# Graph attention layer: the last row block loaded in smaller pieces, its sums taken bank by bank, the flag on GpSimd

## The edit

Five things change. The last row block is loaded one chunk at a time, and its last chunk in two pieces of 512 columns (before, only chunks 6 and 7 came alone); TensorE waits for each piece where it first turns it. In the last row block TensorE signals after each of the six banks; ScalarE copies that bank, and VectorE adds and scales that bank's tiles at once. The last row block's chain on VectorE is shorter: a predicated copy in place of a multiply and an add, x lowered by 1 in advance on GpSimd, max and add in one instruction, and 6 instructions for the reciprocal square root in place of 12. The look over `seen` takes two instructions fewer on VectorE and one more is in `extremes`. The flag is worked out by GpSimd behind its reduction of the bounds, no longer by VectorE behind the output. The diff, without the lines that stay as they are between changes:

```diff
...
         adj_loaded = [[sem(f"adj_loaded{m}{half}") for half in range(2)] for m in range(CH // 2)]
-        end_loaded = [[sem(f"end_loaded{c}{half}") for half in range(2)] for c in range(4)]
+        alone_loaded = [[sem(f"alone_loaded{c}{half}") for half in range(2)] for c in range(CH + 3)]
         seen_made = sem("seen_made")
...
-        def alone_at(s, c):
-            return c if s == 0 and c < 2 else c - CH + 4 if s == S - 1 and c >= CH - 2 else None
-        def loaded(eng, s, c):
-            m = c // 2
-            for half in range(2):
-                if alone_at(s, c) is None:
-                    eng.wait_ge(adj_loaded[m][half], (s + (m > 0)) * 16)
-                else:
-                    eng.wait_ge(end_loaded[alone_at(s, c)][half], 16)
+        def pieces(s):
+            if s == S - 1:
+                return [(D * c, D) for c in range(CH - 1)] + [(ND - D, D // 2), (ND - D // 2, D // 2)]
+            if s == 0:
+                return [(0, D), (D, D)] + [(2 * D * m, 2 * D) for m in range(1, CH // 2)]
+            return [(2 * D * m, 2 * D) for m in range(CH // 2)]
+        def landing(s, d0, half):
+            if s == S - 1:
+                return alone_loaded[2 + d0 // D + (d0 % D > 0)][half], 16
+            if s == 0 and d0 < 2 * D:
+                return alone_loaded[d0 // D][half], 16
+            m = d0 // (2 * D)
+            return adj_loaded[m][half], (s + (m > 0)) * 16
+        def loaded(eng, s, d):
+            if any(d == d0 for d0, _ in pieces(s)):
+                for half in range(2):
+                    eng.wait_ge(*landing(s, d, half))
...
-        def seed(link, v, r):
+        def seed(link, v, r, magic=0x5F3759DF):
...
             link(nc.vector.tensor_scalar(r.bitcast(I32), v.bitcast(I32), 1, None, ALU.logical_shift_right))
-            return nc.vector.tensor_scalar(r.bitcast(I32), r.bitcast(I32), -1.0, float(0x5F3759DF), ALU.mult, ALU.add)
+            return nc.vector.tensor_scalar(r.bitcast(I32), r.bitcast(I32), -1.0, float(magic), ALU.mult, ALU.add)
...
-            def load(s, c, chunks):
+            def load(s, d0, doubles):
                 if s:
-                    pool.wait_ge(turned_done, ((s - 1) * CH + c + chunks) * D)
-                    pool.wait_ge(seen_made, ((s - 1) * CH + c + chunks) * D + 1)
-                left = COLS * (c % 2)
+                    pool.wait_ge(turned_done, (s - 1) * ND + d0 + doubles)
+                    pool.wait_ge(seen_made, ((s - 1) * ND + (d0 + doubles + D - 1) // D * D) + 1)
+                m, left, w = d0 // (2 * D), 2 * P * (d0 % (2 * D)), 2 * P * doubles
                 for half in range(2):
-                    made = end_loaded[alone_at(s, c)][half] if chunks == 1 else adj_loaded[c // 2][half]
-                    nc.gpsimd.dma_start(marks4[:, c // 2, HALF * half:HALF * half + HALF, left:left + COLS * chunks],
-                                        adj_halves[s, half, :, :, COLS * c:COLS * (c + chunks)]).then_inc(made, 16)
+                    nc.gpsimd.dma_start(marks4[:, m, HALF * half:HALF * half + HALF, left:left + w],
+                                        adj_halves[s, half, :, :, 2 * P * d0:2 * P * d0 + w]) \
+                        .then_inc(landing(s, d0, half)[0], 16)
             pool.wait_ge(w_loaded, 32)
-            for c in range(2):
-                load(0, c, 1)
-            for c in range(2, CH, 2):
-                load(0, c, 2)
+            for d0, doubles in pieces(0):
+                load(0, d0, doubles)
...
                         sum_of_squares()
+                    if s == S - 1 and c == 7:
+                        pool.wait_ge(x_loaded, 16)
+                        rows = block_rows(s)
+                        nc.gpsimd.tensor_scalar(rows, rows, -1.0, None, ALU.add).then_inc(x_lowered, 1)
                     if s and c == 0:
...
                         normed(nc.gpsimd).then_inc(out_ready, 1)
-                    if s + 1 < S and alone_at(s + 1, c) is not None:
-                        load(s + 1, c, 1)
-                    elif s + 1 < S and c % 2:
-                        load(s + 1, c - 1, 2)
+                    for d0, doubles in pieces(s + 1) if s + 1 < S else ():
+                        if (d0 + doubles - 1) // D == c:
+                            load(s + 1, d0, doubles)
...
             nc.gpsimd.partition_all_reduce(bounds[:], bound[:], P, RMAX).then_inc(bounds_ready, 1)
+            pool.wait_ge(bounds_ready, 1)
+            link(nc.gpsimd.tensor_tensor(beyond[:, 0:1], bounds[:, 0:1], bounds[:, 1:2], ALU.add))
+            link(nc.gpsimd.tensor_scalar(beyond[:, 0:1], beyond[:, 0:1], LIMITS[0], None, ALU.is_le))
+            for limit, n, test in ((LIMITS[1], 2, ALU.is_le), (LIMITS[2], 2, ALU.is_ge), (LIMITS[3], 3, ALU.is_le),
+                                   (0.5, 4, ALU.is_le)):
+                link(nc.gpsimd.tensor_scalar(beyond[:, 1:2], bounds[:, n:n + 1], limit, None, test))
+                link(nc.gpsimd.tensor_tensor(beyond[:, 0:1], beyond[:, 0:1], beyond[:, 1:2], ALU.mult))
+            nc.gpsimd.tensor_scalar(flag[:], beyond[:, 0:1], 0.0, None, ALU.is_equal).then_inc(flag_ready, 1)
...
                 one(s, s % 2, s == 0, s == S - 1)
-            take_sums(S - 1)
-            exp_below(S - 1)
+            act.wait_ge(agg_ready, S - 1)
+            for kind in range(2):
+                for b, (k0, k1) in enumerate(SPANS):
+                    act.wait_ge(bank_done, AB * kind + b + 1)
+                    copy(raw[:, kind, k0:k1], acc[:, AB * kind + b, 0:GC * (k1 - k0)].rearrange("p (k c) -> p k c", c=GC)) \
+                        .then_inc(bank_out, 1)
+            act.wait_ge(last_below, 1)
+            nc.scalar.activation(below, below, ACT.Exp).then_inc(last_exp, 1)
...
                 link(nc.vector.tensor_copy(bound[:, 0:1], stat[:]))
-                nc.vector.tensor_scalar(bound[:, 1:2], bound[:, 1:2], -1.0, None, ALU.mult).then_inc(bound_ready, 1)
+                link(nc.vector.tensor_scalar(bound[:, 1:2], bound[:, 1:2], -1.0, None, ALU.mult))
+                nc.vector.tensor_tensor(bound[:, 3:4], bound[:, 0:1], bound[:, 3:4], ALU.max).then_inc(bound_ready, 1)
...
                 dve.wait_ge(seen_made, n + 1)
-                left = COLS // 4 * (c % 2)
-                both = seen[:].rearrange("p (t w) -> p t w", t=2)
-                nc.vector.tensor_tensor(both, both, marks32[:, c // 2, 2 * i:2 * i + 2, left:left + COLS // 4], ALU.bitwise_or) \
+                left, tiles, w = COLS // 4 * (c % 2), slice(2 * i, 2 * i + 2), COLS // 4
+                if n // D == S * CH - 1:
+                    w //= 2
+                    left, tiles = left + w * (i // 2), slice(HALF * (i % 2), HALF * (i % 2) + HALF)
+                both = seen[:].rearrange("p (t w) -> p t w", w=w)
+                nc.vector.tensor_tensor(both, both, marks32[:, c // 2, tiles, left:left + w], ALU.bitwise_or) \
                     .then_inc(seen_made, 1)
...
                     link(nc.vector.tensor_tensor(seen[:, 0:left], seen[:, 0:left], seen[:, left:2 * left], ALU.bitwise_or))
-                link(nc.vector.tensor_scalar(odd[:], seen[:, 0:left].bitcast(U8), -EDGE / 2, None, ALU.add))
-                link(nc.vector.tensor_tensor(odd[:], odd[:], odd[:], ALU.mult))
-                link(nc.vector.tensor_scalar(odd[:], odd[:], EDGE ** 2 / 4, None, ALU.is_equal))
-                link(nc.vector.tensor_reduce(bound[:, 4:5], odd[:], AX_X, ALU.min))
-                nc.vector.tensor_scalar(bound[:, 4:5], bound[:, 4:5], -1.0, None, ALU.mult).then_inc(bound_ready, 1)
+                link(nc.vector.scalar_tensor_tensor(odd[:], seen[:, 0:left].bitcast(U8), -EDGE, seen[:, 0:left].bitcast(U8),
+                                                    ALU.add, ALU.mult))
+                nc.vector.tensor_reduce(bound[:, 4:5], odd[:], AX_X, ALU.max, apply_absolute_value=True) \
+                    .then_inc(bound_ready, 1)
...
-            dve.wait_ge(high_free, S * AB + AB)
-            dve.wait_ge(low_free, S * AB + AB)
             dve.wait_ge(hsum_ready, 1)
             dve.wait_ge(ab_ready, 1)
-            link(aggregate(nc.vector, link, S - 1))
+            dve.wait_ge(dev_free, (S - 1) * 16)
+            for kind in range(2):
+                for b, (k0, k1) in enumerate(SPANS):
+                    dve.wait_ge(bank_out, AB * kind + b + 1)
+                    tiles = slice(k0, k1)
+                    link(nc.vector.tensor_tensor(sums[:, kind, tiles], raw[:, kind, tiles, 0:F1], raw[:, kind, tiles, F1:GC], ALU.add))
+                    link(nc.vector.tensor_tensor(sums[:, kind, tiles], sums[:, kind, tiles],
+                                                 ab[:, kind, (S - 1) * T + k0:(S - 1) * T + k1].to_broadcast([P, k1 - k0, F1]),
+                                                 ALU.mult))
+            link(nc.vector.tensor_tensor(sums[:, 0], sums[:, 0], sums[:, 1], ALU.add))
+            link(nc.vector.tensor_scalar(alone, sums[:, 0, :, F:F1], 0.0, None, ALU.is_le))
```

(46 more changed lines are left out.)

## The computation

```python
h = x @ W                                   # x 8192x64, W 64x64
f1, f2 = h @ a[:64, 0], h @ a[64:, 0]
e = leaky_relu(f1[:, None] + f2[None, :], 0.01)
e = where(adj > 0, e, -1e12)                # adj 8192x8192 int32, 0 or 1
h_prime = softmax(e, axis=1) @ h
y = x + elu(h_prime)
out = (y - mean(y)) / sqrt(var(y) + 1e-5)   # over the 64 features
```

## The kernel as it stood

| what | before |
|---|---|
| time, median of 3 runs | 698.31 us (696.58 to 698.4) |
| profiled execution: its time, its span | 698.27 us, 696.5 us |
| TensorE matmul busy | 622.5 us (89%) |
| VectorE busy | 590.2 us (85%) |
| ScalarE busy | 568.6 us (82%) |
| GpSimd busy | 262.8 us (38%) |
| queue of the `adj` loads, share of 16 DMA engines | 96.0% |
| longest group | ScalarE L496, 538.7 us |

### One profiled run, no edit

The page is one execution under the profiler, slowest core; times in us unless marked ns, Lnnn a source line. Parts: engine busy times, 40 slices in busy tenths (PEclk is TensorE's granted clock), DMA queues, the critical chain, the costliest instruction groups (busy, mean ns, idle before and its releaser), DMA issues.

```text
span 696.5 us, 23362 instructions
## 1 busy us (share of the span) xinstructions
PE 622.5 (89%) x10470; PEld 615.4 (88%) x10470; DVE 590.2 (85%) x977; ACT 568.6 (82%) x597; POOL 262.8 (38%) x306
## 2 busy tenths in 40 slices
PE   4788779999999998999989998999989989899960
PEld 4688779999999998999989998999989989899960
DVE  3679999889988998889968897789968888698986
ACT  2696767999969994999959995899959997699920
POOL 4199963332352239812352212512324203511200
PEclk9999999999999999999999999999999999999995
DMA  8999999999999999999999999999999999999300
GB/s 163 106 109 109 108 108 97 108 108 109 109 118 109 108 109 118 108 110 109 115 112 109 109 108 118 108 109 109 108 118 109 109 109 119 109 109 107 32 16 17
DMA packets 40550, 72.86 MB, mean 105 GB/s; under 512 B 1536, under 2 KB 9728, under 8 KB 40448
## 3 DMA queue, kind: packets, MB, share of 16 engines
q0 software_dynamic: 35904, 67.11, 96.0%
q1 hardware_dynamic: 2336, 2.36, 1.1%
q10 hardware_dynamic: 2208, 1.87, 1.0%
HBM read 270.57 MB, written 2.10 MB: 391 GB/s over the span
## 4 chain that ended last, share of the span: by engine, by line
PE 61%; DMA 14%; DVE 10%; issue 6%; POOL 5%; another core or an unknown queue 2%; ACT 2%; ACTq 0%; DVEq 0%; POOLq 0%
PE acc L886 48%; DMA marks<-in_adj_dram 13%; PE turned L870 12%; DVE edges L629 2%; DVE edges L623 2%; DVE seen L652 2%; POOL tree L419 1%; POOL tree L421 1%; PE acc L821 1%; ACT signs L496 1%; DMA w_in<-in_L_gnn_W_dram 1%; POOL marks L366 1%; ACT raw L462 1%; POOL tree L399 0%
## 5 line engine op out<-in xcount | busy, mean ns | idle before, releaser
L496 ACT ACTIVATE signs<-f1row,f2huge 128x1024 fp8e4<-128x1024 f32 x512 | 538.7, 1148 | 21.3 <-DVE edges L623 19.7
L886 PE MATMUL acc<-parts,edges 128*128 128x130 f16 x8192 | 513.5, 221 | 6.2 <-DVE edges L623 3.3
L886 PEld LDWEIGHTS acc<-parts,edges 128*128 128x128 fp8e5 x8192 | 481.3, 98 | 7.8 <-DVE f1row L565 4.3
L623 DVE TENSOR_TENSOR edges<-turned,signs 128x512 int32<-128x512 int32 x256 | 175.8, 687 | 68.7 <-PE turned L870 62.7
L652 DVE TENSOR_TENSOR seen<-seen,marks 128x512 int32<-128x512 int32 x256 | 215.8, 843 | 0.3
L870 PE MATMUL turned<-ident,marks 128*128 128x128 bf16 x2048 | 157.1, 220 | 33.9 <-DMA marks<-in_adj_dram 20.3
L629 DVE TENSOR_TENSOR edges<-turned,edges 128x512 int32<-128x512 int32 x256 | 174.7, 682 | 0.3
L870 PEld LDWEIGHTS turned<-ident,marks 128*128 128x128 bf16 x2048 | 125.2, 98 | 38.7 <-DVE edges L629 24.5
L366 POOL DMA_DIRECT2D marks<-in_adj_dram x68 | 52.7, 777 | 266.7 <-DVE seen L652 229.8
L462 ACT COPY raw<-acc 128x390 f32<-128x390 f32 (+1 forms) x48 | 18.3, 458 | 66.8 <-PE acc L886 65.9
L257 POOL TENSOR_TENSOR sums<-raw 128x520 f32<-128x520 f32 x7 | 8.0, 1146 | 42.0 <-issue 42.0
(11 more groups left out here) (120 smaller groups left out, 209.5 us busy)
## 6 DMA issues: line engine op xcount, KB each, us to landing
marks<-in_adj_dram POOLq DMA_DIRECT2D x60, 1024.0 KB, 51.0
marks<-in_adj_dram POOLq DMA_DIRECT2D x8, 512.0 KB, 38.4
x_all<-in_x_dram SPq DMA_DIRECT2D x1, 2048.0 KB, 9.1
out_dram<-dev ACTq DMA_DIRECT2D x7, 256.0 KB, 10.7
out_dram<-dev SPq DMA_DIRECT2D x1, 256.0 KB, 2.1
w_in<-in_L_gnn_W_dram ACTq DMA_DIRECT2D x2, 16.0 KB, 5.6
a_in<-in_L_gnn_a_dram ACTq DMA_DIRECT2D x1, 0.5 KB, 6.6
```

The lines of the kernel that those rows point to most:

```text
L496: nc.scalar.activation(signs8[:, d % 4, :, c], f1row[:, side], ACT.Relu, bias=f2huge[:, 2 * d + c:2 * d + c + 1], scale=HUGE, saturate=Fal ...
L623: nc.vector.tensor_tensor(pos32[:, d % 4], turned32[:, d % 2], signs32[:, d % 4], ALU.bitwise_and) \
L886: last = nc.tensor.matmul(at(kind, k), made[:, d % 4, P * k:P * k + P, c], parts[:, t, kind], start=(d == 0 and c == 0 and k == k0), stop= ...
```

## Forecast, written ahead of the run

Loads were taken to set the pace up to the last row block, then TensorE, and VectorE's chain the end. Gains of 4.6 us (TensorE's stops and low clock) and 2.6 us (chain) sum to 7.2, giving 691.1 us, range 688.8 to 694.5.

## Measured

Faster: a run takes 1.5% less time than it did.

| | before | after |
|---|---|---|
| median of 4 runs | 698.36 us (696.58 to 698.65) | 687.41 us (686.41 to 688.5) |
| ratio after to before | | 0.9848, 95% interval 0.983 to 0.9866 |
| profiled execution: its time, its span | 698.27, 696.5 us | 686.93, 685.1 us |
| ScalarE's first copy of the last sums starts | 671.92 us | 665.95 us |
| the last store is issued | 689.40 us | 681.32 us |

The account below looks back on a forecast made before the run.

Parts of the forecast that it names:

- The flag gives nothing.: Kernel's end: flag ends at 691.5 us as the output lands, and 5 us of leaving follow either way; gain nothing.
- the stop ahead of the last row block: TensorE waiting for the late first pair of chunks of the last row block; removing it gains 2.5 us.
- the low clock behind it: TensorE's granted clock of 0.57 over 4.0 us after the first stop; it goes with the stops, gaining about 1.5 us.
- a third pair: TensorE's stop for the third pair of chunks in the last row block; removing it gains about 0.6 us.
- The first chunk: Last row block's loads: loaded alone, a first chunk should land some 9 us sooner, so TensorE's stops go.
- The last chunk in two pieces: Last row block's loads: the last chunk lands several microseconds ahead of its use, so cutting it gives nothing by itself.
- VectorE's chain: VectorE's work behind TensorE in the last row block, said to set the end; shortening gains together 2.6 us.
- the sums bank by bank: VectorE behind TensorE: overlaps ScalarE's copies, but 12 small instructions take longer than 4 large ones; gain 0.3 us.
- the predicated copy: VectorE's chain in the last row block: removes one instruction, gain 0.7 us.
- maximum and addition in one: VectorE's chain in the last row block: max and add in one instruction removes 0.4 us.
- six small steps fewer: VectorE's chain: six of the twelve small steps of about 0.2 us go, removing 1.2 us.
- The way to the slower side: Last row block's loads: narrower pieces a tenth slower lose 8 us over 78 us, about 701 us; chance of slower 0.03.

## Afterwards

### Why the prediction was right in direction and too small

**The main causes of the outcome.** Three gains make up most of the measured 10.95 us. The last row block's smaller pieces take off the stops that TensorE made for late loads: with pairs put back in the changed kernel the time rose from 687.41 to 691.61 us, 4.2 us (3.7 us by the ratios to the kernel before, as those two kernels did not run together). The early flag is worth 3 to 4 us: with the flag back on VectorE behind the output the changed kernel took 690.18 us, 2.8 us more, and with the flag alone moved to GpSimd the old kernel took 693.6 in place of 697.64 us, 4.0 us less. VectorE's shorter chain takes off 2.1 us, read from the two traces and not tried alone: from ScalarE's first copy of the last sums to the store's issue 17.48 us before, 15.37 after. Together that is 8.6 to 10.3 us. The rest is not assigned: single executions of the kernel before lie up to 3.9 us apart.

**The step that failed: "The flag gives nothing."** The prediction saw that the flag ended at 691.5 us and the last store landed at the same moment, and concluded that the 5 us of leaving the kernel would follow the landing either way. They follow the flag. With a late flag the span ended 5.0 us (old kernel) and 5.2 us (changed kernel with the flag behind the output) behind the flag. With an early flag it ended 1.2 us behind the landing in three kernels and 1.6 us behind it in the fourth, whose VectorE had 2.2 us of idle work behind the output; that is 3.8 to 3.9 us behind the store's issue in all four. The forecast charged both waits with the same time of leaving. The missing 3.3 us are nearly the whole gap of 10.95 - 7.2 = 3.75 us.

**What the 5 us hold: TensorE's branch.** Every engine reads the flag and branches on it. In the kernel before, TensorE's compare-and-branch took 3.65 us, from 692.47 to 696.12 us, while those of SyncE, ScalarE and VectorE took 0.05 to 0.07 us, and the span ended 0.4 us behind it. The branch was as long in every kernel (3.6 to 3.9 us). In the changed kernel it ran from 679.89 to 683.58 us, beside VectorE's last instructions and the store, and was over 0.3 us before the output landed. This could have been read before the forecast: the records are in the trace of the kernel before, though not in the profile's views.

Why TensorE's branch is long is shown only in part. In five of the six profiles a 16 KB instruction packet starts 1.0 to 1.1 us into it; with the flag back on VectorE an 8 KB packet starts 1.2 us and a 16 KB one 1.6 us into it. In windows of 0.4 us behind 693.4 us (before) and of 0.7 us behind 680.5 us (after):

```profile
DMA packets 2, 0.02 MB, mean 61 GB/s; under 512 B 0, under 2 KB 0, under 8 KB 0
## 3 DMA queue, kind: packets, MB, share of 16 engines
q8 instruction: 1, 0.02, 18.3%
q14 instruction: 1, 0.01, 8.6%
```

```profile
DMA packets 1, 0.02 MB, mean 23 GB/s; under 512 B 0, under 2 KB 0, under 8 KB 0
## 3 DMA queue, kind: packets, MB, share of 16 engines
q8 instruction: 1, 0.02, 11.0%
```

The likely reading, which is not shown, is that TensorE jumps over the general version and has to fetch the code behind it. The Trainium skill, "Runtime: NRT & Kernel Launch", section "Instruction fetch mechanics", says that each engine's instruction memory is filled in blocks of 16 KiB through a DMA queue of its own, that prefetch is purely sequential, and that a taken branch whose target is not among the pages held waits until the target page has been fetched by DMA. The 16 KB packet at a fixed place within TensorE's branch agrees. That packet takes 1.2 us of the 3.65 us in the kernel before; what the rest is, whose queue carried it, and why the other engines' branches are short, the traces do not show.

**TensorE's stops: right mechanism, one accidental term.** The forecast was 2.5 us for the stop ahead of the last row block, 1.5 us for the low clock behind it and 0.6 us for a third pair. Both stops went, and came back (2.4 and 1.4 us, with another of 0.4) when the pairs were put back. The low clock was wrongly charged to the stop: with loads by pairs, the clock stayed at 1.00 behind stops of 2.4 us (changed kernel) and 3.0 us (old kernel with the flag moved). The old kernel's profiled execution had happened to meet the 1.2 GHz level there. From 200 us on and while TensorE had work, its stretches at that level began at 273.5, 433.9 and 594.3 us; in the other five profiles they began at 352 to 353 and 512 to 513.5 us, and none near 594 us, whether TensorE stopped there or not. In the two profiles, TensorE's part is 5.97 us: 0.7 us from the row block before, whose loads the change does not touch, 2.6 us for the stop, 1.6 us for the low clock (the first step took 3.88 us in place of 2.26), 0.7 us for the later stop and 0.3 us because ScalarE starts on the first finished bank. By the medians the pieces are worth 4.2 us, near the 4.6 us forecast, but that nearness is in part luck: 1.5 us of the 4.6 stood for the low clock, and with the pairs put back in the changed kernel three stops of 4.5 us together came without any low clock, against the 3.1 us of stops in the forecast. The first chunk, which was to land some 9 us sooner when loaded alone, landed at 582.6 us in place of 593.8 with its pair, 11.3 us sooner.

**The last chunk in two pieces** was said to give nothing by itself, and nothing in the traces contradicts it; it was not tried alone. But TensorE came closer to the loads: in the old kernel the last chunk was whole at 653.75 us, 7.0 us before TensorE first turned it (660.8 us); in the changed kernel the second piece landed at 654.2 us and TensorE began on the last chunk at 655.1 us, 0.8 us later. Cut in two, each piece had 5 to 6 us to spare, as the first landed at 649.1 us and the second was first turned at 659.6 us.

**VectorE's chain: right.** The forecast was 2.6 us (0.3 for the sums bank by bank, 0.7 for the predicated copy, 0.4 for maximum and addition in one, 1.2 for six small steps fewer); measured were 2.1 us to the store and 0.3 us more in the earlier start of the copies. The bank by bank sums gave nothing within the chain: from the first copy to the end of the scaled sums it was 4.95 us before and is 5.1 us now, because 12 instructions of 0.29 to 0.36 us replace four of 0.7 us. The other three gave 2.2 us of the 2.3 forecast: from there to the store 12.5 us before, 10.3 us now.

**The way to the slower side did not occur.** The forecast's main rival, about 701 us, was that narrower pieces move a tenth slower. In the last row block's loads, from 600 to 640 us, the smaller pieces moved 107 GB/s, against 108 GB/s in the same stretch before, so the rate per byte hardly fell.

### What to carry to other kernels

A branch that every engine takes at the end of a kernel can have a cost of its own behind the value it reads: here TensorE's took 3.6 to 3.9 us, so that the end came 5 us behind a late flag, but only 1.2 us behind the last landing once the flag was early. So when two waits end together, do not give both the same remainder; work the flag out early, on an engine with nothing to do. And where loads set the pace and compute follows for the last block, cut that block's pieces smaller from its first piece on: TensorE can then start on what has landed. Here that removed every stop for a load in the last block.

### What the runs showed of the hardware that was not expected

- TensorE's branch on the flag took 3.6 to 3.9 us in all six kernels, wherever in the tail it stood; on SyncE, ScalarE and VectorE the same branch took 0.05 to 0.07 us.
- A low clock behind a stop of TensorE need not come from the stop. At the start of the last row block the mean clock was 0.57 over 4.0 us behind a stop of 2.5 us in one execution, and 1.00 behind stops of 2.4 and 3.0 us in two others, whose low stretches (the 1.2 GHz level) came elsewhere.
- The first instruction packet came 1.9 to 2.1 us behind the flag in all six kernels.
- On GpSimd the flag's eleven instructions on one element per partition took 5.0 us (673.94 to 678.98 us) in the changed kernel, on VectorE twelve took 2.2 us in the old one (689.3 to 691.5 us); and GpSimd began them 7.1 us behind its reduction's record. GpSimd's slowness cost nothing, as its flag was ready 2.3 us ahead of the store.
